# A graph-network kernel whose adjacency build loads TensorE's registers in two sets of eight

### Which function is being tuned?

```python
edge_index = jnp.stack([src, dst])
h = jnp.maximum(_layernorm(x, axis=-1), 0.0)
x = x + _L0_gnn_ref(h, W_lin, W_agg, edge_index)     # segment mean of x[src] at dst, two products, norm
h = jnp.maximum(_layernorm(x, axis=-1), 0.0)
x = x + _L1_gnn_ref(h, edge_index, ...)              # two mean aggregations, three dense layers
h = jnp.maximum(_layernorm(x, axis=-1), 0.0)
x = x + _L2_gnn_ref(h, edge_index, ...)              # segment mean of x[dst] at src
h = jnp.maximum(_layernorm(x, axis=-1), 0.0)
x = x + _L3_gnn_ref(h, edge_index, ...)              # attention both ways, segment softmax
```

### What does the change do?

TensorE's loop gets two sets of eight registers. Set `here` is loaded once ahead of the loop. The loop makes 28 turns; each loads set `after`, works off eight chunks by `here`, loads `here` for the next turn, and works off eight chunks by `after`. The same loads, waits and matmuls are issued, and one load more, at the end, whose numbers nobody uses. The other engines' programs are unchanged.

```diff
-            with t.Fori(0, CH[1] // RING_D) as g:
-                turn = load_row(t, cell_turn[:, bass.ds(g * RING_D, RING_D)], 1, BQ * BANK * (BANDS - 1) + CELLS)
+            def turns(regs, g):
+                t.load(regs, tabs[:, bass.ds(g * RING_D, RING_D)])
+
+            def chunks(regs, g):
                 for j in range(RING_D):
-                    t.wait_ge(slot_free, turn[j] & 63)
+                    turn = t.snap(regs[j], min_val=1, max_val=BQ * BANK * (BANDS - 1) + CELLS)
+                    t.wait_ge(slot_free, turn & 63)
                     t.wait_ge(dst_ready, g * RING_D + j + 1)
                     for b in range(BQ):
-                        last = add_to(t, PS[:, bass.ds((turn[j] & (BQ * BANK)) + b * BANK, QW)],
+                        last = add_to(t, PS[:, bass.ds((turn & (BQ * BANK)) + b * BANK, QW)],
                                       oh_s[j][:, b * P:(b + 1) * P], oh_d[j])
                     last.then_inc(chunk_done, 1)
+
+            here, after = ([t.alloc_register(f"turn{n}_{j}") for j in range(RING_D)] for n in range(2))
+            turns(here, 0)
+            with t.Fori(0, CH[1] // RING_D // 2) as i:
+                turns(after, 2 * i + 1)
+                chunks(here, 2 * i)
+                turns(here, 2 * i + 2)
+                chunks(after, 2 * i + 1)
```

### What did one profiled run look like?

The page is one execution under the profiler, slowest core; times in us unless marked ns, Lnnn a source line. Parts: engine busy times, 40 slices in busy tenths (PEclk is TensorE's granted clock), DMA queues, the critical chain, the costliest instruction groups (busy, mean ns, idle before and its releaser), DMA issues.

```text
span 4026.7 us, 47687 instructions
## 1 busy us (share of the span) xinstructions
PE 2141.7 (53%) x12603; PEld 1200.5 (30%) x12659; DVE 2209.5 (55%) x3520; ACT 847.2 (21%) x1397; POOL 1610.1 (40%) x1455
## 2 busy tenths in 40 slices
PE   1688888796989986720111111111144766555664
PEld 0233333343445553420000000000012664113664
DVE  8998888747830253221111111111179878999877
ACT  0396333201020012000000000000012543222443
POOL 6300333307777773047667676667720000000000
PEclk9799999997999997855555555555587599996698
DMA  1000111142624305343333343333340152000153
GB/s 59 0 0 16 49 49 49 48 160 76 190 57 99 59 1 104 76 101 111 93 102 103 102 106 102 100 102 103 103 43 0 52 177 68 0 0 0 52 177 107
DMA packets 195115, 301.52 MB, mean 75 GB/s; under 512 B 120540, under 2 KB 133818, under 8 KB 194922
## 3 DMA queue, kind: packets, MB, share of 16 engines
q1 hardware_dynamic: 138986, 175.88, 13.9%
q0 software_dynamic: 40512, 62.87, 8.9%
q10 hardware_dynamic: 15552, 61.94, 5.1%
HBM read 191.65 MB, written 88.01 MB: 69 GB/s over the span
## 4 chain that ended last, share of the span: by engine, by line
PE 35%; DVE 20%; another core or an unknown queue 19%; issue 19%; ACT 4%; DVEq 1%; DMA 1%; ACTq 0%; SPq 0%; PEldq 0%
PE PS L536 14%; PE PS L680 6%; DVE arena L1129 5%; PE PS L865 5%; ACT arena L512 3%; PE PS L962 3%; DVE arena L1185 2%; PE PS L1096 2%; PE PS L949 1%; PE PS L474 1%; PE PS L1231 1%; DVE arena L372 1%; DVE score_buf L1117 1%; PE PS L1241 1%
## 5 line engine op out<-in xcount | busy, mean ns | idle before, releaser
L1129 DVE TENSOR_REDUCE arena<-PS 128x1024 f32 (+1 forms) x432 | 506.2, 1214 | 1053.5 <-remote 760.8
L1294 POOL DMA_INDIRECT arena<-T_att,idx x864 | 816.9, 945 | 391.8 <-issue 321.7
L1096 PE MATMUL PS<-arena,pick 128*128 128x512 bf16 x812 | 302.3, 456 | 1174.0 <-DVE arena L1129 663.2
L536 PE MATMUL PS<-arena 128*128 128x400 f16 (+2 forms) x4320 | 753.4, 319 | 236.6 <-issue 132.4
L1467 POOL DMA_INDIRECT order<-arena x400 | 506.3, 1266 | 250.2 <-issue 250.2
L536 PEld LDWEIGHTS PS<-arena 128*128 128x128 f16 (+2 forms) x4320 | 445.0, 135 | 536.1 <-issue 342.2
L1096 PEld LDWEIGHTS PS<-arena,pick 128*128 128x128 bf16 x864 | 52.1, 101 | 1380.2 <-DVE arena L1129 822.7
L1064 ACT COPY arena<-PS 32x1024 bf16<-32x1024 bf16 x108 | 108.1, 1001 | 1403.0 <-remote 924.4
L680 PE MATMUL PS<-arena 128*128 128x512 f16 (+1 forms) x1575 | 318.5, 361 | 88.9 <-issue 75.6
L557 DVE TENSOR_SCALAR arena<-arena 128x512 f16<-128x512 f16 x448 | 278.3, 621 | 61.9 <-PE PS L536 61.0
L614 POOL TENSOR_TENSOR rdeg<-rdeg,arena 128x1600 f32<-128x1600 f32 x48 | 154.2, 3213 | 265.4 <-ACT arena L598 265.4
(11 more groups left out here) (259 smaller groups left out, 2634.8 us busy)
## 6 DMA issues: line engine op xcount, KB each, us to landing
spill<-arena SPq DMA_DIRECT2D x108, 560.0 KB
arena<-spill ACTq DMA_DIRECT2D x108, 560.0 KB, 3.7
arena<-A SPq DMA_DIRECT2D x50, 800.0 KB
A<-arena SPq DMA_DIRECT2D x50, 400.0 KB, 2.4
arena<-A SPq DMA_DIRECT2D x50, 400.0 KB
arena<-T_att,idx POOLq DMA_INDIRECT x864
order<-arena POOLq DMA_INDIRECT x400
T_att<-h SPq DMA_DIRECT2D x2, 1600.0 KB, 12.6
```

The source lines that it names most:

```text
L536: return t.matmul(where, lhsT, rhs, start=False, stop=True, skip_group_check=True)
L1096: last = t.matmul(PS[:, hd * BANK:(hd + 1) * BANK], pick[:, hd, :], sT[:, s:s + QUAD, :].rearrange("p j e -> p (j e)"), start=True, stop=True)
L1129: v.tensor_reduce(cmax[d][:, u:u + 2, bass.ds(i * SLOTS + half * GROUP + q // 2 * QUAD, QUAD)], PS[:, u * BANK:(u + 2) * BANK].rearrange(" ...
L1294: p.indirect_dma_start(out=ring1[:, b, j, :], out_offset=None, in_=T_att[d][:, :], in_offset=bass.IndirectOffsetOnAxis(ap=idx[:, d, k:k + ...
```

### What were the times without the change?

| | |
|---|---|
| time, median of 3 runs | 4021.34 us (4017.85 to 4025.76) |
| the profiled execution's own time | 4028.58 us |
| its span in the profile | 4026.7 us |
| TensorE (PE) busy | 2141.7 us, 53% |
| VectorE (DVE) busy | 2209.5 us, 55% |
| ScalarE (ACT) busy | 847.2 us, 21% |
| GpSimd (POOL) busy | 1610.1 us, 40% |
| the build, from its first chunk to its last | about 363 to 800 us of the span |
| granted TensorE clock from 362.8 to 800 us | 1.00 |

### Faster or slower?

Run time went up by 0.53%.

The changed kernel takes 4047.16 us (median; 4037.54 to 4048.74), the kernel before, on the same chips, 4025.19 us (4017.85 to 4029.01). The ratio is 1.0053, 95% interval 1.0042 to 1.0064: slower by about 0.5%, where 17 us less were forecast.

The account below looks back on a forecast made before the run. The prediction took TensorE to set the build's pace, idling at 56 turn borders. 11 us for branches plus 8 us for waited values, less 2 us of address calculations, made 17 us less: 4004 us, range 3968 to 4018.

Parts of the forecast that it names:

- matmuls "without a pause": Build, within a group: 32 matmuls run in 6.38 us without a pause; TensorE's idle time sits at the 56 turn borders.
- The branch: Every second border of the build loses the loop's end, 0.4 us, times 28 is 11 us less.
- A value waited for: At each border, the first register used is no longer just loaded: 0.15 us less, times 56 is 8 us.
- The address arithmetic: In TensorE's loop, two extra address calculations take back some 2 us of the gain.
- A load holds the sequencer: At borders, the sequencer works in order, so each load's 0.59 us stays between two groups of eight chunks.
- the rival with 15%: Load doesn't hold the sequencer: 0.8 us less per border, 45 us, with branches some 56 us: 3965 us; chance 15%.
- The other side: Doubled loop body: branch backwards fetches instructions anew, 1 us at 28 turns; less the 17, 4032 us; slower 0.05.

### Why was the prediction wrong?

The prediction saw TensorE waiting at the 56 borders between groups of eight chunks, and summed what the change takes from those borders: 11 us for 28 branches, 8 us for a value no longer waited for, less 2 us of address arithmetic. It forecast 4004 us. The change measured 4047.16 us against 4025.19, 0.5% slower.

**The main cause: one register copy more in each chunk, where TensorE's sequencer sets the pace.** The list of what the change issues named loads, waits and matmuls; the register copies were not in it, and their place moved. The new code calls `snap` inside the loop over chunks, so 448 copies stand ahead of the chunks one by one, where the kernel before made eight in one instruction of 0.15 us at the border. A copy's own record lasts 29 ns, but the pause between the weight loads of two chunks grew from 0.31 to 0.40 to 0.43 us, 0.095 us in the mean. That is 7 pauses within each of 56 groups, 392 times 0.095, or 37 us. The borders gave back 13 us, by fewer branches and by the joint copy that left them (their pauses summed to 96.7 us before and 84.0 us after). 37 less 13 is 24 us; the build grew by 23.6 us. With only the copies moved into the loop over chunks, in the kernel before, the time was 4067.35 us against 4028.32, 0.9% more; with only the copies taken together again, in the changed kernel, it was 4016.13 us against 4028.32, 0.3% less. The Trainium skill, Perfetto Trace Analysis, section "Sequencer-only Instruction (DRAIN, etc)", says that the profiled window of such an instruction covers its execution alone, and its fetch, decode and semaphore update not. The trace agrees, with a 29 ns record that costs 95 ns.

**The step that failed: matmuls "without a pause".** The prediction read 32 matmuls in 6.38 us with no idle time as an array at its own pace, so that the sequencer's work within a group was free. The pause of 0.31 us between chunks, marked "issue", stood in its rows and was used only as the measure of what is normal. It was the sequencer at work. Behind one chunk's last weight load, at 503.4 us of the trace before, stand four register operations, at 503.4, 503.5, 503.6 and 503.7 us, and then the next chunk's first weight load at 503.8; in the changed kernel the copy makes them five.

```profile
L580 PEldq ALU_OP  x1: 32/32/32, 503.4 to 503.4; - x1
L581 PEldq ALU_OP  x1: 36/36/36, 503.5 to 503.5; - x1
L536 PEldq ALU_OP  x1: 36/36/36, 503.6 to 503.6; - x1
L536 PEldq FUSED_REGOPS  x1: 42/42/42, 503.7 to 503.7; - x1
```

The array is quicker than that. In the kernel before with a second register load in each turn, 21 weight loads with their matmuls followed each other in 3.55 us, 0.169 us each, where the array had work waiting; in the kernel before they came every 0.20 us (6.38 / 32), so in each chunk the array stood about 0.1 us. The profile's model of where a matmul ends counted that as busy. In the same run a stretch at half the clock did not lengthen its group (8.33 us from start to start, against 8.39 us at the full clock): there too the array was not the limit. The Trainium skill, TensorE: Matmul & The Clock Gate, section "Wait — 56ns, not 53.3ns?", gives the columns over 2.4 GHz and 2.5 ns more as the spacing of back-to-back matmuls; an estimate from that page for 400 columns is 169 ns. The trace agrees where the array had work waiting (0.169 us), and with 0.20 us in the kernel before it is above, so the matmuls there were not back to back.

**The branch: right.** The prediction gave 0.4 us to each branch that goes. With two groups in each turn and no loading ahead, the border without a branch fell from 1.72 to 1.30 us and the time to 4016.74 us against 4028.32, 12 us less; 11 were forecast.

**A value waited for: wrong, 0 and not 8 us.** Of the 0.3 us between the load's end and the first use, the prediction gave half to waiting for the value. The record that fills it is the joint copy of 0.15 us, which its rows did not show. With two sets, loads ahead and joint copies the kernel takes 4016.13 us; with the same long loop and each load directly ahead of its use, 4016.74 us. Loading ahead brought nothing that can be measured.

**The address arithmetic: right in size.** The prediction took back 2 us for it. With two sets and joint copies the two pauses of a long turn are 1.77 and 1.34 us, with the load directly ahead of its use 1.72 and 1.30 us; 28 times 0.09 us is 2.5 us.

**A load holds the sequencer: right.** After the change, the copy that reads the set loaded long before still starts only at 502.3 us, when the other set's load of 0.59 us, begun at 501.6, has ended. A second load in each turn, one that is read, put two records end to end (570.3 and 570.9 us) and cost 32 us over 56 turns. So here a register load could be moved but not overlapped, and the rival with 15%, a load that does not hold the sequencer, is ruled out.

**The other side: named, with the wrong cause.** The prediction's way to slower was a longer loop body whose branch fetches instructions anew. The long body alone measured 0.3% faster, and its pause at the branch is 1.72 us where it was 1.71. The times of both rivals, 3965 and 4032 us, lay outside the stated range of 3968 to 4018 us, so the range was narrower than the prediction's own list of what could happen.

### What carries over to other kernels?

Where "issue" ends an engine's small, regular pauses between its instructions, suspect that its sequencer sets the pace, whatever the busy share says. Then count every register operation that a change puts into that loop, and charge it about 0.1 us, as measured here, and not the length of its record. Register copies that stand side by side became one instruction here (eight in 0.15 us); the same copies spread over the loop cost eight steps. Loading a second set of registers ahead hid nothing, since the load is executed by the sequencer of the engine that uses the registers.

### What did the runs show of the hardware that was not expected?

Longer pauses can cost TensorE its clock. In the kernel before with a second register load in each turn, borders grew to about 2.0 us without a matmul (about 1.1 us where the array was still behind), and some to 2.5 us, where one load took about 1100 ns instead of 590. In 26 of its 56 groups the first matmuls ran at the lower clock. The windows of matmuls before one such border of 2.48 us, just behind it, and after that (length, busy time by engine from PE on, then the granted clock, 0.50 in the second row):

```profile
557.00:561.30 4.30, 4.30 (x23) 1.93 (x21) 4.07 (x15) 2.24 (x2) 0.70 (x1) 1.00 0.00 0
563.85:567.10 3.25, 3.25 (x10) 1.56 (x11) 1.67 (x7) 0.00 (x0) 0.00 (x0) 0.50 0.00 0
567.20:571.10 3.90, 3.90 (x23) 2.07 (x21) 3.09 (x11) 1.31 (x1) 0.00 (x0) 0.99 0.00 0
```

The clock fell from 2.4 to 1.2 GHz over the pause and ten matmuls ran at half speed. Most of the other drops stand behind pauses of 1.95 to 1.99 us with loads of the usual length. From 362 to 833.3 us that kernel was granted 0.91, the kernels before and after 1.00 in their builds. Pauses of 1.3 to 1.7 us in the kernel before did not do this. In between the runs show both: behind a pause of 1.83 us the clock fell with the two sets and joint copies (0.63 from 547.5 to 550.9 us), and behind one of 1.87 us in the kernel before the group of 32 matmuls took its usual 6.38 us. The lower clock itself cost almost nothing here, since the sequencer set the pace: the build of that run grew by 37.6 us, and 36 us of it are the second load with its step, 56 times 0.65 us (from 570.29 to 570.94 us at one border).
